# A graph layer and an expert layer: another plan for when node tiles begin, when their sums are taken, and when the count groups end

### What is the reference?

```python
x = x + gnn(layernorm(x), ...)     # 6250 nodes x 256, 200000 edges, 16 relations
x = x + ffn(layernorm(x), ...)     # 8 experts, 2 of them for each node

def gnn(h, relvectors, w_ih, w_hh, b_ih, b_hh, edge_src, edge_dst, edge_rel):
    msg = h[edge_src] + relvectors[edge_rel]
    red = jax.ops.segment_sum(msg, edge_dst, num_segments=h.shape[0])
    return _gru_cell(red, h, w_ih, w_hh, b_ih, b_hh)

# ffn: two experts by top_k of x @ Wg + bg, then the sum over both of
#      gelu(x @ W1[e] + b1[e]) @ W2[e] + b2[e]   (256 -> 512 -> 256)

# the edges come sorted by destination, and destination = 6250 * u ** 2 for uniform u,
# so low nodes have many edges and high nodes few
```

### What was edited?

The plan reserves six standard deviations of the binomial count of edges, and 100 more, where it kept a flat 2000 edges. A tile takes its sums two half steps after it begins, where it took them at once; it may begin two half steps ahead of the time at which its groups are done. No tile begins ahead of half step 16. The count groups are spread over 154 half steps in place of 160. The space of 6 half steps between tiles stays.

```diff
-FREE_FROM = HALVES - 22
+FREE_FROM = HALVES - 28
...
+def edges_to(t):
+
+    p = sqrt(T * t / N)
+    return E * p, 6 * sqrt(E * p * (1 - p)) + 100
...
-            row = GROUPS if t == TILES - 1 else min(GROUPS, ceil((E * sqrt(T * (t + 1) / N) + SLACK) / GE))
+            row = GROUPS if t == TILES - 1 else min(GROUPS, ceil(sum(edges_to(t + 1)) / GE))
...
-            row = max(0, floor((E * sqrt(T * t / N) - SLACK) / GE))
+            row = max(0, floor((edges_to(t)[0] - edges_to(t)[1]) / GE))
...
-    order, begin, h, left = [], [], 0, list(range(TILES))
+    order, begin, h, left = [], [], WJOBS, list(range(TILES))
     while left:
-        can = [t for t in left if ready[t] <= h]
+        can = [t for t in left if ready[t] <= h + 2]
...
+READ = [h + 2 for h in BEGIN]
...
-        read = [t for t, h in zip(ORDER, BEGIN) if h < row - HEAD + 2 and t >= BOUNDARY]
+        read = [t for t, h in zip(ORDER, READ) if h < row - HEAD + 2 and t >= BOUNDARY]
...
-        read = [t for t, h in zip(ORDER, BEGIN) if h <= ADDED_AT[b] and t <= BOUNDARY]
+        read = [t for t, h in zip(ORDER, READ) if h <= ADDED_AT[b] and t <= BOUNDARY]
...
-                begun = sum(h <= ADDED_AT[b] for h in BEGIN)
+                begun = sum(h <= ADDED_AT[b] for h in READ)
...
-                t, h = ORDER[i], BEGIN[i]
+                t, h = ORDER[i], READ[i]
...
-                    for i in stage_of(h, 0):
+                    for i in stage_of(h, 2):
                         fast_sums(i)
```

### What does the profiler show before the change?

One profiled execution on the slowest core, in us unless ns is written; L12 is line 12 of the kernel. 1 busy time (PEld: TensorE's weight loads), 2 busy tenths in 40 slices (PEclk: granted clock), 3 DMA queues, 4 the chain that ended last, 5 costly groups with the idle time before them and its releaser, 6 DMA issues. The chain is left out here.

```text
span 2081.9 us, 39989 instructions
## 1 busy us (share of the span) xinstructions
PE 1512.3 (73%) x14228; PEld 1275.5 (61%) x14228; DVE 1102.2 (53%) x3967; ACT 710.4 (34%) x1538; POOL 1020.6 (49%) x948
## 2 busy tenths in 40 slices
PE   1367878787776887677777777775564548999993
PEld 1345756675665665566666666664454547999992
DVE  7654545544454454445556656666533355555551
ACT  7222323332232332233222222221111225777662
POOL 1464555445444354544555555545556323555553
PEclk7568889877887777788889867875676668999997
DMA  8654233333233332332333333323237314555556
GB/s 289 174 170 125 72 87 87 97 94 105 63 100 102 90 88 75 101 88 76 98 101 106 107 104 104 97 79 86 76 89 257 80 47 101 93 95 96 97 94 149
DMA packets 136167, 220.59 MB, mean 106 GB/s; under 512 B 27761, under 2 KB 101046, under 8 KB 134688
## 3 DMA queue, kind: packets, MB, share of 16 engines
q0 software_dynamic: 63872, 123.12, 24.2%
q1 hardware_dynamic: 72096, 94.84, 15.3%
HBM read 169.05 MB, written 57.76 MB: 109 GB/s over the span
## 5 line engine op out<-in xcount | busy, mean ns | idle before, releaser
L660 POOL DMA_INDIRECT ring<-h_table,idx x728 | 714.0, 981 | 738.0 <-PE P L1576 482.0
L773 ACT ACTIVATE amat<-P 128x300 f16<-128x300 f32 (+3 forms) x608 | 235.0, 427 | 813.0 <-remote 438.2
L1641 PE MATMUL P<-hs,amat 128*126 128x256 f16 (+4 forms) x2646 | 402.3, 303 | 11.1 <-issue 11.1
L1623 PE MATMUL P<-cone,lone 128*128 128x294 f16 (+3 forms) x840 | 187.1, 323 | 242.3 <-ACT amat L773 141.4
L1641 PEld LDWEIGHTS P<-hs,amat 128*126 128x126 f16 (+4 forms) x2646 | 327.2, 150 | 18.4 <-issue 11.1
L1128 DVE TENSOR_SCALAR lone<-iota,slo 128x128 f16<-128x128 f16 x840 | 217.3, 259 | 149.4 <-remote 103.1
L714 POOL DMA_INDIRECT out_rows<-yo,xrows x112 | 176.9, 1579 | 162.4 <-DVE yo L1513 113.6
L1129 DVE TENSOR_SCALAR cone<-iota,comb 128x294 f16<-128x294 f16 (+3 forms) x840 | 253.1, 303 | 0.0
L1623 PEld LDWEIGHTS P<-cone,lone 128*128 128x128 f16 x840 | 76.5, 109 | 279.5 <-ACT amat L773 156.9
L669 POOL DMA_INDIRECT expert_rows<-xrow,slots x100 | 120.8, 1208 | 121.1 <-DVE slots L1258 90.7
L1856 PE MATMUL P<-xh,w_all 128*128 128x256 f16 x896 | 157.6, 274 | 0.0
(11 more groups left out here) (239 smaller groups left out, 2859.9 us busy)
## 6 DMA issues: line engine op xcount, KB each, us to landing
raw<-in_L_ffn_W_dram SPq DMA_DIRECT2D x32, 512.0 KB
xrows<-expert_rows SPq DMA_DIRECT2D x56, 257.0 KB, 3.3
ring<-h_table,idx POOLq DMA_INDIRECT x728
w_parts<-parts SPq DMA_DIRECT2D x16, 512.0 KB
w_all<-w_parts SPq DMA_DIRECT2D x8, 1024.0 KB
h_in<-h_table SPq DMA_DIRECT2D x25, 250.0 KB
x<-in_x_dram SPq DMA_DIRECT2D x25, 250.0 KB
out_rows<-x SPq DMA_DIRECT2D x25, 250.0 KB
```

Of the source, the lines that this page charges most:

```text
L660: nc.gpsimd.indirect_dma_start(out=ring[:, r, j, :], out_offset=None, in_=h_dram, in_offset=bass.IndirectOffsetOnAxis(ap=idx[:, slot, g * ...
L773: nc.scalar.activation(amat[:, b % 2, :, s * aw:(s + 1) * aw], P[2 + g % 2][:, 0:HIS * aw].rearrange("p (h w) -> p h w", w=aw), ACT.Copy). ...
L1623: nc.tensor.matmul(P[2 + g % 2][:, 0:HI * aw], lone[:, (seq + n) % BUFS, :], cone[:, (seq + n) % BUFS, 0:HI * aw], start=(n == 0), stop=(n ...
L1641: nc.tensor.matmul(to, amat[:, b % 2, hi, 0:used], hs[:, hi, part * D:(part + 1) * D], start=(hi == 0 and part == 0), stop=False)
```

### How long did it take before?

| | us |
|---|---|
| median of 3 runs | 2068.04 |
| lowest, highest | 2065.74, 2080.04 |
| the profiled execution's own time | 2083.73 |
| its span in the profile | 2081.9 |
| TensorE busy | 1512.3 (73% of the span) |
| VectorE busy | 1102.2 (53%) |
| ScalarE busy | 710.4 (34%) |
| GpSimd busy | 1020.6 (49%) |

### What did the forecast say?

The prediction took a chain of tiles to set the end of the gather loop, with the loop not bound by GpSimd's gather issue. Its sum was 2068 - 24 (drain) + 15 (tile in loop) + zero (packing) = 2059 us, range 2036 to 2080.

### Did it help?

Run time went up by 0.61%.

The changed kernel took 2085.17 us, median of 28 runs (2070.58 to 2100.27); the kernel before, run beside it, 2073.60 us, median of 28 runs (2060.15 to 2097.98). The ratio is 1.0061, with a 95% interval of 1.0042 to 1.0081: slower by 12.6 us (0.0061 x 2073.6), give or take 4 us. The predicted time was 2059 us, a gain of 9 us, in a range up to 2080.

A forecast was written before the change was run, and what follows sets the result against it.

The forecast's parts named there:

- The 24 us behind the loop: After the last gathered sums: last two tiles begin earlier, so the drain to the last slots falls from 56.4 to 32.2 us.
- One tile more in the loop for 15 us: In the gather loop: one more tile runs inside, part of it fitting in GpSimd's gaps, adding 15 us.
- a price of about 17 us a tile: In the gather loop: half steps of 6.7 us before tiles, 9.2 us with some 19.5 tiles under way.
- Packing the count groups into 154 half steps instead of 160 shifts work and adds none; I take zero: In the loop's counting part: denser count groups only move work, at a cost of zero.
- The strongest way to the other side: r gate waits for VectorE's sums behind count builds: 1.5 us for each of 25 tiles, 37 us, giving 2096 us.

The follow-up runs named there:

- the last two runs: Kernel before with count groups over 154 half steps, alone: 1.0043; the same with sums taken two half steps into a tile: 1.0057.

### Why was the prediction wrong?

The forecast was 2059 us: 24 us less from the last gathered sums to the last slots of the tiles, for which the expert stage waits, and 15 us more in the loop ahead of them. The kernel became 12.6 us slower.

**The 24 us behind the loop held.** It was said that with the last two tiles begun at half steps 175 and 181 in place of 181 and 187, 32.2 us would be left from the last gathered sums to the last slots in place of 56.4. The changed kernel took 32.3 us.

**One tile more in the loop for 15 us agrees with the runs, which are coarse here.** With the last five tiles put back and all else of the change kept, the kernel was slower by 12 us than the changed one (1.0119 against 1.0061), while 21.5 us came back behind the loop: the tile cost the loop 9.5 us, with some 11 us of uncertainty. The 15 us came from a price of about 17 us a tile, for which the first sums were taken to stand at half step 19; they stand at 18, and by the same working the loop then takes 7.1 us a half step ahead of them and 9.1 behind, which makes about 15 us a tile.

**"Packing the count groups into 154 half steps instead of 160 shifts work and adds none; I take zero" failed.** With this alone the kernel before became 9 us slower (1.0043, interval 1.0018 to 1.0067), and with the groups over 142 half steps 41 us slower (1.0199, 1.0130 to 1.0267). Work is indeed only shifted: in the changed kernel TensorE's busy time is 1511.5 us against 1512.3. But time isn't shifted one for one, since a half step that loses its counting keeps most of its length: 7.1, 7.2 and 7.4 us over 22, 28 and 40 of them. A half step taken from the counting part gives back less: 5.8 against 7.7 us in the run over 142, two tiles' work moved with them in both numbers. What holds up a half step without counting was not separated. Its gathers are issued one each 1.26 us, 5.0 us for the four of a half step, which is a lower bound and not reached: over the 296 us of the run over 142, GpSimd still waits 60.4 us for TensorE. TensorE does its part there at a granted clock of 0.67, 0.66 and 0.62 of full speed, against 0.78 to 0.80 beside the counting, and is busy 164 of the 296 us, waiting for ScalarE and VectorE in between.

The Trainium skill, "TensorE: Matmul & The Clock Gate", section "What's actually happening", says that a clock gate follows how busy TensorE has been. The trace agrees: in the changed kernel TensorE is busy 75% of the part with counting at 0.79 of full speed, and 62% of the part without at 0.66.

**The rest of the loop was left out of the sum.** By the ratio and the time saved behind it the loop grew by 36.7 us, not 15. Counted each in the loop (time lost plus what was saved behind it in that run's trace): the tile 9.5 us, the packing 9.1 + 1.6 = 11 us, the later sums 3.1 + 3.3 = 6 us; some 10 us are left, and the uncertainties of the terms add up to more than that. The changed kernel with its last five tiles put back (1.0119) and the kernel before with the packing and the later sums alone (1.0057) differ almost only in the earlier first and middle tiles; they are 13 us apart, with an uncertainty of 12 us, so that is where the rest may lie; it was not shown, nor why. The traces point to the start of the loop: at half step 42 the changed kernel is 33.5 us behind the kernel before (436.3 against 402.8 us), and at the last gather 22.9 us, though part of the first figure is work that is only done earlier. Moving the first tile alone back by two half steps gave 3 us, and 5 us with the count groups put back too, with uncertainties of 8 and 9 us. The later sums alone, 1.0015 with an interval of 0.9981 to 1.0049, are no difference that can be measured.

**The strongest way to the other side was named wrong.** It was the r gate waiting for sums taken in its own half step, 1.5 us for each tile. In the trace of the changed kernel nothing on TensorE waited for the instruction that finishes the sums, and the later sums alone cost 3 us with an uncertainty of 7, not 37.

**The main cause of the outcome:** the 24 us saved behind the last gather were paid back in the loop, which grew by 36.7 us where 15 were forecast. The largest part that a run shows by itself is the packing of the count groups, taken at nothing: 9 us of time alone, with an uncertainty of 5, and 41 us when tripled. The tile's own work is next, 9.5 us and not clear of noise. With the count groups put back to 160 half steps the changed kernel stays at 1.0056, since the plan then lets the last tile begin two half steps later, which costs 11.1 us behind the loop: the packing buys the earlier last tile for about what it gives. The remaining 10 us or so stay open; that they fall on earlier first and middle tiles is argued from two runs, not shown by one of its own.

Two readings of the traces misled on the way. A wait of 11.7 us of VectorE at the start, new with the change, looked like the whole loss; with the first tile two half steps later it was 3.9 us, and the time fell by 3 us with an uncertainty of 8. And TensorE's idle time for ScalarE's moves of the counts rose from 141.4 to 174.0 us; these are its rows in the view of waits of the kernel before, the changed one, and the run over 142 half steps (total us, times, longest us):

```profile
PE P L1623 <- ACT amat L773: 141.4, 71, 6.5
```

```profile
PE P L1630 <- ACT amat L780: 174.0, 80, 8.2
```

```profile
PE P L1623 <- ACT amat L773: 142.3, 85, 8.9
```

The third kernel is 41 us slower than the first at the same wait, so this wait doesn't measure the loss.

### What carries over to other kernels?

When two streams of work share a loop, ask what the loop costs when one of them is taken out of it: here a half step kept 7.2 us without its counting, so an earlier end of the counting had to buy something worth more than it cost. A chain behind a loop can be read to about a microsecond from one trace (32.3 us in the changed kernel, 33.1 us in the one with its first tile moved and the same last tiles); what moving it forward costs inside the loop needs a run of its own, best with the disputed step made three times as large. And look at the profiled execution's own time beside the median first: here the two traces were 1 us apart and the kernels 12.6 us.

### What did the runs show of the hardware?

TensorE's granted clock averaged 0.78 to 0.80 of full speed over the parts of the loop with counting, where it was busy 74 to 76% of the time, and 0.62 to 0.67 over the parts without, where it was busy 55 to 62%. Within the second group the clock doesn't follow the busy share: 0.67 with TensorE busy 86.68 of 157 us (55%), 0.66 with 124.30 of 201 us (62%), 0.62 with 164.36 of 296 us (56%). In the changed kernel GpSimd issued its gathers, each of 128 rows of the node table, at one each 1.26 us where nothing held them up (0.95 us each and 0.30 us between). Executions of the kernel before spread over 2060.15 to 2097.98 us in 28 runs, three times the difference sought, and the kernel before took 2116.29 us on the chip of the last two runs against 2073.6 us to 2077.6 us in the other comparisons; only ratios taken against the kernel before on the same chip could be set side by side.
